# Local attention layers of a transformer stack: scores in two pieces placed apart, the token stretches by twelve DMAs a batch, MLP weights by halves, and a new order of all pieces

## The diff under test

- The scores of a tile stay two pieces of 64 matmuls, but `s0` (mask and first half of the heads) and `s1` are placed apart. In the order of PE, taken modulo one tile, it was q0, wo, t0, t1, u1, u0, p, s0, s1, q1; now it is wo, s0, p, t0, u0, u1, t1, s1, q0, q1.
- The stretches of x: eleven DMAs fill partitions 0 to 63 of `XW`; one more (`xc`), which waits for the eleven, copies them to partitions 64 to 127. Twelve a batch in place of 22.
- `w1` and `b1` are loaded as a gate half and a value half, each with its own semaphore and place; the load of the scale table has a place of its own (`lsc`).
- Every number in the four tables is new. The output product of a tile moves from place 8266 to 10468, the last MLP product of a batch from 23219 to 30279.

```diff
-    TILE = {"radd1": 527, "radd0": 612, "q1": 781, "sq1": 1048, "q0": 1107, "ro1": 1109, "nrm0": 1119, "sq0": 1405,
-            "ro0": 1597, "nrm1": 1619, "ssum": 1634, "halo": 1942, "rt": 2157, "t1": 3368, "kT": 3549, "t0": 4299,
-            "qT": 4510, "s0": 4686, "s1": 4687, "mx": 4966, "pn": 5400, "ex": 5798, "sum": 6386, "p": 6680,
-            "PT": 6774, "u1": 7512, "u0": 7609, "uT1": 7666, "uT0": 7750, "wo": 8266, "xxa": 8426}
-    BATCH = {"xs": 0, "sh": 78, "xd": 4612, "fd": 9481, "frs": 12427, "fst": 12598, "fn": 15381, "fzT": 16086,
-             "ft": 16162, "fg": 18233, "fge": 18353, "fa": 18897, "fgm": 19057, "fo": 23219, "xxf": 23497}
-    LAYER = {"tab": 16000, "lvo": 8000, "wv0": 15677, "wv1": 15678, "we0": 15771, "we1": 15772,
-             "lqk": 32207, "lln": 46136, "lw1": 48997, "lb1": 49107, "lw2": 53419}
-    EDGE = {"e0": 25397, "e1": 26497, "e2": 28397, "e3": 28447, "out": 30797}
+    TILE = {"radd0": 1492, "radd1": 1646, "q0": 1974, "q1": 1990, "sq0": 2034, "sq1": 2235, "ro0": 2342,
+            "nrm1": 2412, "ro1": 2459, "ssum": 2597, "nrm0": 2942, "rt": 3013, "halo": 3530, "t0": 4615, "t1": 4809,
+            "qT": 4888, "kT": 4971, "s0": 5516, "s1": 5841, "mx": 6001, "ex": 6278, "pn": 6741, "sum": 7782,
+            "p": 8542, "PT": 8661, "u0": 9621, "u1": 9630, "uT0": 9949, "uT1": 9967, "xxa": 10463, "wo": 10468}
+    BATCH = {"sh": 0, "xs": 56, "xd": 6844, "xc": 7364, "fd": 15547, "frs": 20272, "fst": 20834, "fn": 21580,
+             "fzT": 23214, "ft": 23284, "fg": 24280, "fge": 24524, "fa": 27351, "fgm": 27493, "fo": 30279,
+             "xxf": 30562}
+    LAYER = {"lsc": 5000, "tab": 16000, "lvo": 8000, "wv0": 15539, "wv1": 15540, "we0": 15658, "we1": 15659,
+             "lqk": 33133, "lln": 53313, "lwg": 54395, "lwa": 57355, "lbg": 54576, "lba": 57703, "lw2": 60303}
+    EDGE = {"e0": 32501, "e1": 32679, "e2": 35587, "e3": 35551, "out": 37943}
...
             if piece in ("u0", "u1"):
...
-                pe.wait_ge(*xw[m % 2].at(352 * (m // 2 + 1)))
+                pe.wait_ge(*xw[m % 2].at(192 * (m // 2 + 1)))
...
             if piece == "fg":
...
-                    pe.wait_ge(*L.ld_w1.at(16 * l + 16))
+                    pe.wait_ge(*L.ld_wg.at(16 * l + 16))
...
             if piece == "fa":
+                if b == 0:
+                    pe.wait_ge(*L.ld_wa.at(16 * l + 16))
...
-                sp.dma_start(w1, d["dW1"][l]).then_inc(*L.ld_w1.dma())
+                sp.dma_start(w1[:, 0:DI], d["dW1"][l][:, 0:DI]).then_inc(*L.ld_wa.dma())
...
-                for u in range(2):
-                    w = XW[m % 2][64 * u:64 * u + 64]
-                    sp.dma_start(w[0:32, 1, 0, 0:64], x[96:128, 0, 0:64]).then_inc(*got.dma())
...
+                w = XW[m % 2]
+                sp.dma_start(w[0:32, 1, 0, 0:64], x[96:128, 0, 0:64]).then_inc(*got.dma())
...
+            if piece == "xc":
+                m = l * NB + k
+                got, w = xw[m % 2], XW[m % 2].rearrange("p t k f -> p (t k f)")
+                sp.wait_ge(*got.at(192 * (m // 2) + 176))
+                sp.dma_start(w[64:128, :], w[0:64, :]).then_inc(*got.dma())
```

More of the change, by code:

```diff
@@ L1480, in batch @@
                 if b == 0:
-                    act.wait_ge(*L.ld_b1.at(16 * l + 16))
+                    act.wait_ge(*L.ld_bg.at(16 * l + 16))
                 if m < NF:
@@ L1563, in batch @@
             if piece == "fgm":
+                if b == 0:
+                    dve.wait_ge(*L.ld_ba.at(16 * l + 16))
                 dve.wait_ge(*S.fge.at(m + 1))
@@ L1684, in load @@
                 sp.dma_start(wo, d["dWo"][l]).then_inc(*L.ld_vo.dma())
-            if piece == "lw1":
+            if piece == "lwg":
+                sp.wait_ge(*S.fg_ps.at(NB * l))
+                sp.dma_start(w1[:, DI:2 * DI], d["dW1"][l][:, DI:2 * DI]).then_inc(*L.ld_wg.dma())
+            if piece == "lwa":
                 sp.wait_ge(*S.fa_ps.at(NB * l))
-                sp.dma_start(w1, d["dW1"][l]).then_inc(*L.ld_w1.dma())
+                sp.dma_start(w1[:, 0:DI], d["dW1"][l][:, 0:DI]).then_inc(*L.ld_wa.dma())
+            if piece == "lbg":
+                sp.wait_ge(*S.fge.at(NB * l))
+                sp.dma_start(b1[:, 3:6], d["db1"][l][:, 3:6]).then_inc(*L.ld_bg.dma())
+            if piece == "lba":
+                sp.wait_ge(*S.fgm.at(NB * l))
+                sp.dma_start(b1[:, 0:3], d["db1"][l][:, 0:3]).then_inc(*L.ld_ba.dma())
             if piece == "lln":
@@ L1693, in load @@
                 sp.dma_start(w2, d["dW2"][l]).then_inc(*L.ld_w2.dma())
[L1694 to L1697, removed]
+            if piece == "lsc":
                 sp.wait_ge(*S.tab.at(l))
@@ new lines, in sp_program @@
+                w = XW[m % 2]
+                sp.dma_start(w[0:32, 1, 0, 0:64], x[96:128, 0, 0:64]).then_inc(*got.dma())
+                sp.dma_start(w[0:33, 1, 0, 64:128], x[95:128, 0, 64:128]).then_inc(*got.dma())
+                sp.dma_start(w[0:1, 1, 1, 64:128], x[127:128, 0, 64:128]).then_inc(*got.dma())
+                sp.dma_start(w[32:64, :, 0, 0:64], x[0:32, :, 0:64]).then_inc(*got.dma())
+                sp.dma_start(w[33:64, :, 0, 64:128], x[0:31, :, 64:128]).then_inc(*got.dma())
@@ new lines, in sp_program @@
+                sp.dma_start(w[0:64, :, 1, 0:64], x[0:64, :, 0:64]).then_inc(*got.dma())
+                sp.dma_start(w[1:64, :, 1, 64:128], x[0:63, :, 64:128]).then_inc(*got.dma())
+                sp.dma_start(w[0:64, :, 2, 0:64], x[32:96, :, 0:64]).then_inc(*got.dma())
+                sp.dma_start(w[0:64, :, 2, 64:128], x[31:95, :, 64:128]).then_inc(*got.dma())
+                sp.dma_start(w[0:64, :, 3, 0:64], x[64:128, :, 0:64]).then_inc(*got.dma())
+                sp.dma_start(w[0:64, :, 3, 64:128], x[63:127, :, 64:128]).then_inc(*got.dma())
@@ L1829, in load_d @@
     C.top = C.TOTAL - LAST
-    L = C.loads("ld_rope ld_sc ldd_q ldd_k ldd_vo ldd_w1 ldd_w2 ldd_b1 ldd_ln")
+    L = C.loads("ld_rope ld_sc ldd_q ldd_k ldd_vo ldd_wg ldd_wa ldd_w2 ldd_bg ldd_ba ldd_ln")
     wqk, wvT, wo, w1, w2 = sb([128, 2048]), sb([128, 8, 128]), sb([128, 8, 128]), sb([128, 682]), sb([128, 3, 128])
@@ L1838, in load_d @@
     sp.dma_start(wqk[:, 1024:2048], d["dWqk"][0][:, 1024:2048]).then_inc(*L.ldd_k.dma())
-    sp.dma_start(w1, d["dW1"][0]).then_inc(*L.ldd_w1.dma())
+    sp.dma_start(w1[:, DI:2 * DI], d["dW1"][0][:, DI:2 * DI]).then_inc(*L.ldd_wg.dma())
+    sp.dma_start(w1[:, 0:DI], d["dW1"][0][:, 0:DI]).then_inc(*L.ldd_wa.dma())
     sp.dma_start(ln, d["dln"][0]).then_inc(*L.ldd_ln.dma())
     sp.dma_start(w2, d["dW2"][0]).then_inc(*L.ldd_w2.dma())
-    sp.dma_start(b1, d["db1"][0]).then_inc(*L.ldd_b1.dma())
-    L = namedtuple("Loads", "ld_rope ld_sc ld_q ld_k ld_vo ld_w1 ld_w2 ld_b1 ld_ln")(
-        L.ld_rope, L.ld_sc, L.ldd_q, L.ldd_k, L.ldd_vo, L.ldd_w1, L.ldd_w2, L.ldd_b1, L.ldd_ln)
+    sp.dma_start(b1[:, 3:6], d["db1"][0][:, 3:6]).then_inc(*L.ldd_bg.dma())
+    sp.dma_start(b1[:, 0:3], d["db1"][0][:, 0:3]).then_inc(*L.ldd_ba.dma())
+    L = namedtuple("Loads", "ld_rope ld_sc ld_q ld_k ld_vo ld_wg ld_wa ld_w2 ld_bg ld_ba ld_ln")(
+        L.ld_rope, L.ld_sc, L.ldd_q, L.ldd_k, L.ldd_vo, L.ldd_wg, L.ldd_wa, L.ldd_w2, L.ldd_bg, L.ldd_ba,
+        L.ldd_ln)
     return namedtuple("LoadsD", "L wqk wvT wo w1 w2 b1 ln rope scb")(L, wqk, wvT, wo, w1, w2, b1, ln, rope, scb)
```

## The program it belongs to

```python
# INNER = 16 heads * 64, WINDOW = 32, DIM_INNER = 341, DEPTH = 6
def shift_tokens(t):                       # second half of the features comes from the token before
    a, s = jnp.split(t, 2, -1)
    s = jnp.pad(s, ((0, 0), (1, 0), (0, 0)))[:, :-1]
    return jnp.concatenate([a, s], -1)

def attn_layer(x, Wqkv, qs, ksc, Wo):
    q, k, v = heads(x @ Wqkv)
    q, k = l2norm(q) * qs, l2norm(k) * ksc
    q = q * cos * scale + rotate_half(q) * sin * scale
    k = k * cos / scale + rotate_half(k) * sin / scale
    # windows of 32 queries see 64 keys: their own window and the one before it, masked
    sim = jnp.where(mask, -max, jnp.einsum('bhwie,bhwje->bhwij', bq, bk2) * 8.0)
    out = jnp.einsum('bhwij,bhwje->bhwie', softmax(sim), bv2)
    return out.reshape(b, n, INNER) @ Wo

def ffn_layer(x, g, bln, W1, b1, W2, b2):
    hg = (layernorm(x) * g + bln) @ W1 + b1
    a, gate = jnp.split(hg, 2, -1)
    return a * gelu(gate) @ W2 + b2

for i in range(DEPTH):
    x = attn_layer(shift_tokens(x), ...) + x
    x = ffn_layer(shift_tokens(x), ...) + x
```

## Baseline

| what | value |
|---|---|
| time, median of 3 | 4440.64 us (4433.11 to 4443.05) |
| profiled execution, own time | 4443.1 us |
| span of the profile | 4441.8 us |
| TensorE (PE) matmuls busy | 3889.8 us (88%) |
| VectorE (DVE) busy | 3369.6 us (76%) |
| ScalarE (ACT) busy | 3333.1 us (75%) |
| GpSimd (POOL) busy | 2873.2 us (65%) |
| first to last scores of the last stage (L1303) | 1439.5 to 4375.1 us |
| PE busy, 1800 to 4300 us | 2392.2 of 2500 us |
| DMA packets | 290201, of them 273104 under 512 B |

### Its profile

The page is one execution under the profiler, slowest core; times in us unless marked ns, Lnnn a source line. Parts: engine busy times, 40 slices in busy tenths (PEclk is TensorE's granted clock), DMA queues, the critical chain, the costliest instruction groups (busy, mean ns, idle before and its releaser), DMA issues.

```text
span 4441.8 us, 144706 instructions
## 1 busy us (share of the span) xinstructions
PE 3889.8 (88%) x60160; PEld 3060.0 (69%) x60160; DVE 3369.6 (76%) x6090; ACT 3333.1 (75%) x5144; POOL 2873.2 (65%) x2624
## 2 busy tenths in 40 slices
PE   7888466656886899999999999999999999999998
PEld 5666355545664677777787787777777777786778
DVE  4665898983555977888888788778778877887785
ACT  4665688884444887888888888778778877887786
POOL 1111788882434877777777777667667766776774
PEclk9999787888998999999999999999999999999999
DMA  2000000000000011111111111111111111111011
GB/s 63 2 2 2 1 1 1 1 1 28 2 2 20 17 24 23 31 32 29 23 32 32 23 30 25 29 31 27 24 26 27 33 27 22 34 23 25 21 24 35
DMA packets 290201, 94.92 MB, mean 21 GB/s; under 512 B 273104, under 2 KB 284560, under 8 KB 289424
## 3 DMA queue, kind: packets, MB, share of 16 engines
q1 hardware_dynamic: 289552, 85.67, 8.4%
HBM read 23.79 MB, written 2.10 MB: 6 GB/s over the span
## 4 chain that ended last, share of the span: by engine, by line
PE 74%; issue 8%; DVE 7%; POOL 5%; ACT 5%; DMA 0%; POOLq 0%; DVEq 0%; ACTq 0%; SPq 0%
PE ps L1337 15%; PE ps L1273 8%; PE ps L1325 8%; PE ps L1274 7%; PE ps L1303 6%; PE ps L1282 5%; PE ps L1379 3%; PE ps L1373 3%; PE ps L1390 3%; PE ps L1314 2%; DVE arena L617 2%; PE ps L363 2%; PE ps L1293 1%; ACT arena L512 1%; PE ps L352 1%
## 5 line engine op out<-in xcount | busy, mean ns | idle before, releaser
L1622 POOL TENSOR_TENSOR arena<-arena 128x1024 f32<-128x1024 f32 x384 | 731.5, 1905 | 576.2 <-ACT arena L1426 576.2
L1616 POOL TENSOR_TENSOR arena<-arena 128x1024 f32<-128x1024 f32 x384 | 902.6, 2372 | 12.0 <-DVE arena L1524 11.8
L1337 PEld LDWEIGHTS ps<-arena 128*128 128x128 f32 x6144 | 709.2, 192 | 13.3 <-issue 5.3
L1337 PE MATMUL ps<-arena 128*128 128x128 f32 x6144 | 717.2, 275 | 0.0
L1523 DVE TENSOR_TENSOR arena<-ps,arena 128x1024 f32<-128x1024 f32 x384 | 468.7, 1221 | 212.6 <-ACT arena L1410 206.8
L1635 POOL TENSOR_TENSOR arena<-arena 128x1024 f32<-128x1024 f32 x192 | 365.8, 1905 | 189.3 <-DVE arena L1552 189.3
L1415 ACT ACTIVATE arena<-ps 128x1024 f32<-128x1024 f32 x192 | 196.7, 1025 | 385.7 <-PE ps L1282 382.8
L227 POOL TENSOR_SCALAR arena<-arena 128x2 f32<-128x2 f32 x256 | 73.1, 286 | 613.5 <-DVE arena L221 602.2
L1524 DVE TENSOR_TENSOR arena<-ps,arena 128x1024 f32<-128x1024 f32 x384 | 465.8, 1213 | 0.0
L1410 ACT ACTIVATE arena<-ps 128x1024 f32<-128x1024 f32 x384 | 390.1, 1016 | 86.1 <-PE ps L1274 72.9
L1532 DVE TENSOR_REDUCE arena<-arena 128x32 f32<-128x2048 f32 x192 | 437.9, 2281 | 1.2 <-issue 1.2
(11 more groups left out here) (251 smaller groups left out, 8818.3 us busy)
## 6 DMA issues: line engine op xcount, KB each, us to landing
arena<-arena SPq DMA_DIRECT2D x960, 32.0 KB
arena<-in_dWqk SPq DMA_DIRECT2D x12, 512.0 KB, 4.8
arena<-arena SPq DMA_DIRECT2D x96, 64.0 KB
arena<-arena SPq DMA_DIRECT2D x96, 63.5 KB
arena<-arena SPq DMA_DIRECT2D x192, 31.5 KB
arena<-arena SPq DMA_DIRECT2D x288, 0.2 KB
arena<-in_dWvT SPq DMA_DIRECT2D x6, 512.0 KB, 4.3
arena<-in_dWo SPq DMA_DIRECT2D x6, 512.0 KB, 5.4
```

The source lines that it names most:

```text
L1337: i = pe.matmul(p[:, 0:128], o[:, u, c, :], w[:, u, c, :], start=(u == c == 0), stop=(u == 1 and c == 7))
L1616: pool.tensor_tensor(a1[:, half], a1[:, half], T2[:, half], ALU.add).then_inc(*radd[g].up())
L1622: pool.tensor_tensor(a3, a3, bc(ss[:, 16 * g:16 * g + 16], 2, 64), ALU.mult).then_inc(*nrm[g].up())
```

## On the chip

Run time went down by 2.7%.

The kernel after takes 4315.61 us (median; 4311.7 to 4322.98), the kernel before beside it 4436.88 us: a ratio of 0.9731, 95% interval 0.9706 to 0.9755. That is 121 us less.

A forecast was written before the change was run, and what follows sets the result against it. The prediction took PE to bound the last stage. From 4441 us it took 95 us of issue gap and added 15 us for start and end: 4361 us, between 4305 and 4435 us, with chance 0.80 of faster.

The forecast's parts named there:

- PE bounds the last stage: Last stage: PE's matmul groups are nearly gapless; other engines hold back little, 13.6 us and 2.7 us ahead of two transpose lines.
- PE ran out of instructions in the scores: Score matmuls, last stage: 126.1 us of issue in 82 places is PE lacking instructions; separating s0 and s1 halves dense runs.
- 75% of the gap would go, 95 us: Issue gap ahead of the scores: about 4.0 us of matmuls between the halves takes away 95 of 126.1 us.
- The charge of 15 us for the deeper pipeline: Start and end: pipeline deeper by two tiles for attention, seven for the MLP, more work behind the last tile; adds 15 us.
- twelve DMAs in place of 22 change nothing on the path: Stretches of x: fewer DMAs a batch remove nothing on the path, at most leave queues freer; no time counted.
- The counter-case, waits for the softmax in each tile: Each tile: PE waits for softmax and norms, 0.7 us in 192 tiles, 134 us, giving 4480 us; chance of slower 0.12.

## Afterwards

### Why the prediction was right, and what it mis-sized

The main cause, first: in the kernel before, TensorE (PE) ran out of instructions inside the scores of the local layers. A tile's scores are 128 matmul passes with their weight loads, 256 instructions in 1.6 us, and instructions come in blocks of 256. All 81 gaps over 0.6 us inside the scores lie at the same place of such a block. They made 126.1 us of idle time with no engine as releaser; with the two halves of the scores apart 5.1 us are left, and the kernel is 121 us faster (4436.88 to 4315.61 us, ratio 0.9731, interval 0.9706 to 0.9755). With only the place of the second half put back beside the first, the new kernel takes 4431.92 us and 116 of the 121 us are lost.

The 121 us are a sum of several things, by estimates from the steps between PE's records. At the edges of the blocks of instructions, in the scores or not, PE lost 154 us in the old kernel and 9 us in the new one: 145 us won. The old kernel's gaps were also followed by a granted clock of 0.50 in 12 stretches (one in the new), which is some 13 us more. Changing to the second half of the scores and back costs about 36 us. And of the 116 us that the halves put together lose, 77 us are at block edges; the rest is longer waits for PSUM slots (75 us), less those 36 us. So the second half in its new place also filled time in which slots come free.

Where a tile's time goes on PE, from 2000 to 4200 us, worked out from the traces (from one weight load to the next, so that a wait counts to the piece ahead of it; us a tile):

| kernel | all | scores | transposes t | q, k projections |
|---|---|---|---|---|
| before | 15.60 | 2.49 | 1.00 | 2.92 |
| after | 14.97 | 1.85 | 1.18 | 3.15 |
| after, scores adjacent | 15.60 | 1.66 | 1.66 | 3.12 |
| before, second half of the scores later | 15.94 | 1.78 | 0.99 | 4.39 |

The column "all" is good to about 0.1 us, since the window cuts tiles. The scores lose 0.64 us a tile, which in 192 tiles is 123 us; the other columns move both ways, as a wait or a change of piece counts to the piece ahead of it.

**That PE bounds the last stage** held: its busy time is unchanged (3889.8 and 3889.3 us), and the idle time taken away came out of the end almost in full.

**That PE ran out of instructions in the scores, and that placing the halves apart ends it,** held. It was assumed in the prediction from "issue" alone; the blocks show it. With the halves apart the gap was gone in the new order and in the old one (0.6 us).

**That 75% of the gap would go, 95 us,** was too careful: 96% went, 121 us. The argument compared the work between the halves (4.0 us by busy times; 3.6 us in the new kernel's trace) with the longest gap (2.4 us), which is not the time that a block needs: in the old kernel's trace, packets of instructions started no less than 3.4 us apart. Played with 4.1 us a block, fitted on the kernel before, the instructions of the new order leave 0.5 us, and that would have said "all of it". The same calculation was far too high for other orders: 220 us of gaps with the halves adjacent, where 62 us of issue are listed and the time rose by 116 us; 93 us with the second half behind half of u, where the time rose by 57 us. In both, much of the rise was waiting for PSUM slots and not for instructions. So a fixed 4.1 us a block is not the rule; what sets it stays open.

**The charge of 15 us for the deeper pipeline** was not paid. In the last 120 us of the new kernel PE idles 12.8 us, in the last 102 us of the old one 12.6; more MLP work behind the last tile is work, and was only moved. These two terms, 26 + 15 us, are 41 of the 45 us between the forecast of 4361 us and 4315.61 us; the other 4 are the kernel before, 4436.88 us beside the new one and not 4441 us.

**That twelve DMAs in place of 22 change nothing on the path, since no PE group waits for a DMA,** was wrong. On the old order the twelve gave 15 us (ratio 0.9967, interval 0.9947 to 0.9986); why stays open. On the new order, going back to 22 costs 33 us, as the issues of 0.65 us each hold SyncE's queue and the next layer's weights start too late: five stops of PE, 30 us. A row of PE's waits before the change could not show this, since the order that makes it matter did not exist.

**The counter-case, waits for the softmax in each tile,** did not come in the kernel after, and is real: with only the second half of the scores moved later in the old order, the gap fell to 0.6 us, PE waited 134.7 us for the subtraction behind the scores' maximum to give its PSUM slot free, and the kernel took 4506.58 us, 68 us more than the old kernel beside it. With that maximum placed later too it took 4491.78 us, with the waits at other slots. So the separation takes the gap away, and it brought time only with the new places of the rest; in the old order the two trials lost it again at the slots. Which of those places are needed was not found out. The loads by halves were not tried by themselves.

### What to carry to other kernels

A gap that the profile puts down to issue, in the middle of a run of one line, is a sign of the instruction supply: count the engine's instructions to the gaps and see whether they share a place in a block. Put slow instructions (here passes of 256 and 512 columns) between runs of very short ones, and then plan the buffers anew, since a piece that is moved apart holds its PSUM slot longer. And when issues of DMAs fill a queue, ask what else stands behind them: here 22 small copies made no stop of PE until a weight load behind them had less time. And when a piece is moved in or out, look at the waits of the pieces beside it: the time it takes may be what lets a buffer come free.

### What the runs showed of the hardware that had not been expected

- PE's instructions come in packets of 16 KB, 256 instructions each (481 packets for 123,253 records), and all 81 gaps inside the scores lie at one place of such a block; PE goes on 2.2 to 3.0 us after the start of a packet that takes 0.9 to 1.5 us. In the last stage of the kernel before, a packet never started more than one block and 33 records before the edge at which PE needs it, and no two started less than 3.4 us apart.
- At twelve of these gaps, of 2.0 to 2.6 us from pass to pass, the granted clock fell from 1.00 to 0.50, from 0.2 us before PE went on to 1.5 us after; at the others between 1500 and 4300 us it stayed at 1.00.
- An idle of 5.8 us of PE in the middle of a stretch of full clock was followed by 4 us at a granted clock of 0.50.
- A DMA of the stretches of x keeps SyncE's queue busy for 0.5 to 0.9 us (medians by line, 0.2 to 64 KB, and 0.5 us for the one copy of 256 KB): 22 a batch take some 15 us of the 31 us that two tiles take. The last copy for the MLP, 0.2 KB, took 2.7 us; why was not looked into.
